# Attention layers on graphs of 64 nodes: VectorE takes the last group's normalisation, and every step list is reordered

### Which function is being tuned?

```python
h = maximum(layernorm(x), 0)                       # x: 128 graphs x 64 nodes x 768
for l in range(2):
    u_left  = h @ (h @ W_left[l].T).T  / sqrt(768)
    u_right = h @ (h @ W_right[l].T).T / sqrt(768)
    u = u_left * (adj_tri + diag_mask) + u_right * adj_tri.T
    e = exp(u) * adj
    ctx = (e / (e.sum(axis=2, keepdims=True) + 1e-10)) @ (h @ W_lin[l].T + b_lin[l])
    mu, sigma = mean(ctx), std(ctx, ddof=1)        # over the 768 features
    h = maximum((ctx - mu) / (sigma + 1e-3) * ln_a[l] + ln_b[l], 0)
out = x + h
```

### What does the change do?

`SHARED_TILES` goes from 2 to 0: no tile is shared any more, and in the last group VectorE centres, scales, shifts, rectifies and adds the residual for all four tiles. Centring becomes a step of its own (`FC`), so that it can stand apart from the rest of `F` in the list. Where the residual of a tile is put, and when it may be loaded, still turns on tile 2 (`APART_FROM`). GpSimd keeps the roots (`CP`). Loading the rows of group 1 gets a step of its own (`XF`). All five lists are reordered, and other weight blocks are split on VectorE: 25 in place of 27.

```diff
-SHARED_TILES = 2
+SHARED_TILES, APART_FROM = 0, 2
-LOW_ON_VECTOR = ((3, 4, 5, 6, 7, 8, 9, 10, 11,), (0, 2, 4, 5, 9, 10,), (2, 3, 6, 7, 8,), (0, 1, 4, 7, 8, 10, 11,))
+LOW_ON_VECTOR = ((0, 5, 6, 7, 8, 9, 10, 11,), (1, 2, 5, 6, 8,), (1, 3, 5, 6, 7, 11,), (0, 1, 6, 7, 9, 10,))
 FIRST_STEPS = """
-    V.0 X.0.1 X.1.1 VD.2 N.0.1 N.1.1 VS.0 X.2.1 N.2.1 V.1 X.3.1 N.3.1 P.0 P.1 P.2 VD.3 V.2 VD.4 M.0.0.2 VS.1 VS.2 X.0.2
-    P.3 M.1.0.2 V.3 X.1.2 VS.3 M.0.2.4 M.1.2.4 VD.5 V.4 VD.6 WL.0 WB.0 V.5 A VS.4 WT.0 WBL.0 VS.5 WA.0 SA.0 SA.1
+    V.0 X.0.1 N.0.1 X.1.1 N.1.1 VS.0 X.2.1 VD.2 P.0 N.2.1 V.1 XF.1 X.3.1 N.3.1 XF.0 WL.0 P.1 VS.1 V.2 VS.2 X.0.2 X.1.2
+    WL.1 VD.3 P.2 P.3 VD.4 M.0.0.2 N.0.2 M.1.0.2 V.3 A M.0.2.4 M.1.2.4 WT.0 XL.2.2 V.4 VD.5 WBL.0 WA.0 WB.0 VD.6
...
 LAST_STEPS = """
-    UC.0 HP.0.2 S.5 U.0 U.1 HA.0.d+b UC.1 EM HP.0.5 HP.0.1 HL.0.11 HP.1.1 HK.0.5 HA.0.c+b HP.0.6 HL.0.12 HK.0.1
-    HA.0.t+b HL.0.22 RES.2 HH.0.11 HK.0.6 FA.1 HP.0.3 EX CP.0 CP.1 EP HH.0.12 HP.0.7 HK.1.1 RES.3 HH.0.22 HP.1.2 HP.0.4
-    FA.3 ET HA.1.d+b HL.0.21 HH.0.21 HH.1.11 CE.0 HK.1.5 CE.1 HK.1.6 C.0 C.1 HL.1.11 F.0 HP.1.5 HP.1.6 HP.1.3 FN.0 F.1
-    HP.1.7 HP.1.4 HA.1.c+b HL.1.12 HH.1.12 HH.1.22 HA.1.t+b HL.1.22 C.2 HL.1.21 FN.1 CP.2 CP.3 FA.2 HH.1.21 CE.2 CE.3
-    FA.0 F.2 FR.0 FR.1 C.3 F.3
+    HP.0.2 UC.0 UC.1 HK.0.5 S.5 HP.0.1 HK.0.1 HK.1.1 EX HH.0.11 HP.0.5 RES.2 U.0 U.1 HA.0.d+b HL.0.11 HK.0.6 EM RES.3
+    HA.0.c+b HA.0.t+b HL.0.12 EP HL.0.22 HH.0.12 HP.1.1 FA.0 HH.0.22 HA.1.d+b CP.0 ET HH.1.11 HH.0.21 HL.1.11 HL.0.21
+    CE.0 HP.0.6 HP.0.3 FA.2 HP.0.7 HK.1.5 HK.1.6 CE.1 HH.1.12 HP.1.2 HP.0.4 HH.1.22 FC.0 F.0 C.0 HA.1.c+b C.1 HP.1.5
+    FC.1 HA.1.t+b HL.1.12 F.1 HL.1.22 HL.1.21 HH.1.21 FA.1 CP.1 CP.2 HP.1.6 CE.2 CE.3 HP.1.3 FC.2 F.2 FC.3 F.3 HP.1.7
+    HP.1.4 C.2 C.3 FA.3 CP.3
...
+                    elif kind == "FC":
+
+                        t = step[1]
+                        row = result(G, t)
+                        dve.wait_ge(c_moments, tile_count(G, t + 1))
+                        dve.wait_ge(c_var, tile_count(G, t + 1))
+                        nc.vector.scalar_tensor_tensor(out=row, in0=row, scalar=mom[:, t, 0:1], in1=vec[:, 1, :],
+                                                       op0=ALU.subtract, op1=ALU.mult).then_inc(f_centred, 1)
                     elif kind == "F":
...
-                        if first == GROUPS - 1:
-                            dve.wait_ge(c_moments, n)
-                            dve.wait_ge(c_var, n)
-                        if not is_shared(G, t):
+                        if first < GROUPS - 1:
                             nc.vector.scalar_tensor_tensor(out=row, in0=row, scalar=mom[:, t, 0:1], in1=vec[:, 1, :],
                                                            op0=ALU.subtract, op1=ALU.mult).then_inc(f_centred, 1)
```

More of the change, by code:

```diff
@@ L92 @@
 FIRST_STEPS = """
-    V.0 X.0.1 X.1.1 VD.2 N.0.1 N.1.1 VS.0 X.2.1 N.2.1 V.1 X.3.1 N.3.1 P.0 P.1 P.2 VD.3 V.2 VD.4 M.0.0.2 VS.1 VS.2 X.0.2
-    P.3 M.1.0.2 V.3 X.1.2 VS.3 M.0.2.4 M.1.2.4 VD.5 V.4 VD.6 WL.0 WB.0 V.5 A VS.4 WT.0 WBL.0 VS.5 WA.0 SA.0 SA.1
-    M.2.0.4 M.3.0.4 S.0 WL.1 V.6 VS.6 WC.0 VD.7 WL.2 N.0.2 XL.2.2 SL.0 WCL.0 VD.8 R.1 R.0 WB.1 WT.1 SY.0 WBL.1 M.4.0.4
-    M.5.0.4 V.7 N.1.2 XL.3.2 VS.7 WA.1 VS.8 WCL.1 R.2 SX.0 VD.9 V.8 R.3 S.1 WC.1 M.6.0.4 WT.2 VD.10 V.9 M.7.0.4 VS.9
-    VS.10 V.10 WB.2 X.2.2 S.2 M.8.0.4 SY.1 VD.11 S.3 X.3.2 VD.12 N.2.2 V.11 WBL.2 RL.1 VS.13 VS.11 M.9.0.4 V.12 VD.13
@@ L98 @@
-    VS.12 VD.14 SL.1 N.3.2 WA.2 WCL.2 WC.2 M.10.0.4 V.13 M.11.0.4 RL.0 RL.3 S.4 V.14 SX.1 VS.14 VL VD.16 RL.2 VD.15
+    V.0 X.0.1 N.0.1 X.1.1 N.1.1 VS.0 X.2.1 VD.2 P.0 N.2.1 V.1 XF.1 X.3.1 N.3.1 XF.0 WL.0 P.1 VS.1 V.2 VS.2 X.0.2 X.1.2
+    WL.1 VD.3 P.2 P.3 VD.4 M.0.0.2 N.0.2 M.1.0.2 V.3 A M.0.2.4 M.1.2.4 WT.0 XL.2.2 V.4 VD.5 WBL.0 WA.0 WB.0 VD.6
+    M.2.0.4 V.5 VS.5 WCL.0 R.1 WC.0 R.0 M.3.0.4 VS.6 WL.2 VD.7 V.6 S.0 M.4.0.4 VD.8 S.1 N.1.2 WB.1 VS.3 WT.1 WBL.1 V.7
+    VS.7 WA.1 VD.9 VS.4 M.5.0.4 VS.8 SA.0 SA.1 WCL.1 SY.0 R.3 V.8 WC.1 VD.10 R.2 M.6.0.4 M.7.0.4 V.9 VD.11 V.10 SX.0
@@ L99 @@
+    SY.1 X.2.2 VS.9 VS.10 N.2.2 SL.0 WT.2 S.2 M.8.0.4 XL.3.2 VD.12 WBL.2 WB.2 VS.12 M.9.0.4 WA.2 VS.11 V.11 WCL.2 RL.1
+    X.3.2 WC.2 V.12 VD.13 S.3 M.10.0.4 VD.14 N.3.2 V.13 S.4 RL.0 M.11.0.4 RL.2 V.14 SX.1 VD.15 SL.1 RL.3 VL VS.13 VD.16
+    VS.14
 """
 PLAIN_STEPS = """
-    TX.1.1 SA.0 HK.0.5 UC.0 UC.1 U.0 U.1 HP.0.2 HA.0.d+b HP.0.5 VX.1 HK.0.1 TX.0.1 EX HA.0.c+b S.5 HP.0.1 EM HP.1.2
-    HK.1.1 HA.1.d+b HP.0.3 HK.0.6 HA.0.t+b HP.1.1 T.0 HP.0.6 SA.1 VX.2 HL.0.22 HH.0.12 TX.3.1 HP.1.4 TL.0 HL.0.11
@@ L105 @@
[L105 to L109, removed]
@@ L110 @@
-    SL.1 VD.12 V.11 VS.13 S.2 M.8.0.4 VD.13 M.9.0.4 FA.3 V.12 VD.14 S.3 V.13 M.10.0.4 M.11.0.4 S.4 VD.15 VS.14 V.14
-    VD.16
+    adj HP.0.2 UC.0 U.0 SA.0 HK.0.5 VS.3 UC.1 HP.0.5 HK.0.1 U.1 EX HK.0.6 HK.1.4 HA.0.d+b HP.1.2 TX.1.1 HH.0.12 S.5
+    HP.0.1 HA.0.c+b HK.1.1 TX.0.1 EP EM HH.0.22 HA.0.t+b HP.0.3 HA.1.d+b HP.1.4 T.0 HP.0.6 VX.1 TX.2.1 HL.0.22 HH.0.11
+    HP.1.1 HP.0.7 SA.1 HK.1.5 T.2 HL.0.11 HL.0.12 TL.0 T.1 HP.1.5 TL.2 ET TX.3.1 HP.0.4 TL.1 HK.1.6 TL.3 T.3 HL.1.11
+    HH.1.11 HP.1.6 HH.1.22 VX.2 VS.4 HA.1.c+b HP.1.3 CP.0 HH.0.21 C.0 HP.1.7 CP.1 HA.1.t+b HH.1.21 HA.1.e+b HH.1.12
@@ L112 @@
+    HL.0.21 HL.1.22 HL.1.21 SL.0 V.3 M.0.0.4 HL.1.12 VX.3 CE.0 CE.1 V.4 M.1.0.4 VD.5 F.0 C.1 M.2.0.4 A SY.0 SX.0 SY.1
+    VS.5 M.3.0.4 VS.6 VD.6 V.5 VD.7 SX.1 V.6 VD.8 F.1 RL.0 S.0 M.4.0.4 M.5.0.4 VS.7 V.7 S.1 VS.8 VD.9 V.8 VD.10 FA.0
+    FA.1 M.6.0.4 VS.9 V.9 VS.10 RL.1 M.7.0.4 CE.2 VD.11 CP.2 F.2 C.2 V.10 VD.12 VS.11 V.11 VD.13 S.2 M.8.0.4 V.12
+    M.9.0.4 C.3 CE.3 F.3 SL.1 RL.3 VD.14 S.3 M.10.0.4 V.13 VS.12 VS.13 FA.2 FA.3 M.11.0.4 RL.2 V.14 CP.3 VD.15 VD.16
+    S.4 VS.14
 """
 CHANGE_STEPS = """
-    TX.1.1 TX.0.1 UC.0 UC.1 HP.0.5 HK.0.5 HK.0.1 T.0 S.5 HK.0.6 HP.0.1 U.0 U.1 HA.0.d+b HA.0.c+b WL.0 EX EP EM TX.3.1
@@ L117 @@
[L117 to L121, removed]
@@ L122 @@
-    S.0 M.4.0.4 VD.8 FA.1 CE.2 VS.5 S.1 M.5.0.4 VS.7 WCL.1 VS.8 V.7 WC.1 WA.1 RL.1 VD.9 F.2 CP.2 V.8 VD.10 M.6.0.4 CE.3
-    VS.9 CP.3 V.9 VD.11 S.2 C.3 V.10 M.7.0.4 M.8.0.4 V.11 F.3 VS.10 S.3 WB.2 RL.2 WT.2 VD.12 WBL.2 FA.2 VD.13 RL.3
-    M.9.0.4 M.10.0.4 VS.11 VS.12 V.12 WCL.2 WC.2 VD.14 FA.3 M.11.0.4 V.13 A V.14 VS.13 VD.15 WA.2 S.4 VX.3 VS.14
+    VX.1 UC.0 UC.1 SA.0 TX.0.1 HK.0.5 TX.1.1 T.0 HP.0.5 U.0 U.1 S.5 HP.0.1 HK.0.1 HK.0.6 HP.0.2 WL.0 EX HA.0.d+b HP.0.3
+    T.3 WL.1 EP HH.0.22 TX.3.1 SL.0 TL.0 SA.1 HK.1.1 EM HP.0.6 HA.0.t+b HP.1.4 HH.0.11 HK.1.4 SL.1 HA.0.c+b HH.0.12
@@ new lines @@
+    TL.3 HP.0.7 T.1 HL.0.22 TX.2.1 VX.3 TL.1 ET HK.1.5 HA.1.d+b T.2 HL.0.11 HL.0.12 CP.0 TL.2 VS.4 HP.1.1 HP.0.4
+    HH.1.11 adj HA.1.e+b HK.1.6 HP.1.2 HA.1.t+b HL.0.21 HL.1.22 SY.0 HA.1.c+b SX.0 HH.1.21 HP.1.5 HL.1.11 HH.0.21
+    HP.1.6 VX.2 HH.1.22 CP.1 V.3 HL.1.21 HH.1.12 WA.0 C.0 HP.1.7 CE.0 SY.1 SX.1 VS.3 HP.1.3 HL.1.12 M.0.0.4 M.1.0.4 V.4
+    CE.1 VD.5 V.5 WT.0 C.1 F.0 F.1 VD.6 C.2 WBL.0 WB.0 WA.1 M.2.0.4 M.3.0.4 V.6 RL.0 VS.5 WT.1 VS.6 WCL.0 VD.7 FA.0
+    FA.1 VS.8 WC.0 CP.2 WB.1 CP.3 S.0 WBL.1 M.4.0.4 M.5.0.4 CE.2 V.7 VD.8 VS.7 WC.1 VS.9 WCL.1 CE.3 VD.9 S.1 V.8
@@ L125 @@
+    M.6.0.4 V.9 C.3 VD.10 M.7.0.4 WL.2 V.10 F.2 F.3 VD.11 S.2 M.8.0.4 WT.2 RL.2 S.3 VS.10 VD.12 WB.2 V.11 VD.13 WA.2
+    WBL.2 VS.11 VS.14 M.9.0.4 RL.1 M.10.0.4 FA.2 VS.12 V.12 WC.2 WCL.2 VD.14 V.13 FA.3 VD.15 S.4 VS.13 A M.11.0.4 V.14
+    RL.3
 """
 NEXT_STEPS = """
-    V.12 FA.3 HP.0.5 SA.0 UC.0 UC.1 S.5 U.0 U.1 VD.14 EM VD.15 HK.0.1 TX.0.1 HP.0.2 HP.1.2 HA.0.d+b HK.0.5 EX HK.0.6
-    TX.3.1 SL.0 FA.0 adj HK.1.1 HP.0.1 VX.1 VX.2 EP HH.0.11 HP.1.1 HA.0.c+b HA.1.d+b VX.3 V.14 TX.2.1 HL.0.11 HH.0.12
@@ L131 @@
[L131 to L135, removed]
@@ L136 @@
-    VD.10 V.13 V.10 V.11 S.2 CE.3 M.8.0.4 VS.10 M.9.0.4 CP.3 SL.1 VS.11 F.2 S.3 F.3 M.10.0.4 M.11.0.4 SY.1 SX.1 S.4
+    HP.0.5 HP.0.2 UC.0 TX.0.1 U.0 U.1 RES.0 UC.1 T.0 V.12 HK.0.1 HK.0.5 HA.0.d+b FA.3 HK.1.1 EX S.5 HP.0.1 HP.1.2
+    TX.2.1 HA.1.d+b EM V.13 T.2 EP VS.13 HK.0.6 HP.1.1 HA.0.c+b TL.2 HH.0.12 HK.1.6 VX.1 VX.2 HP.1.4 TL.0 TX.1.1
+    HA.0.t+b SA.0 HP.0.6 HP.0.3 ET HH.0.22 HH.0.11 HK.1.5 T.3 T.1 HL.0.11 HL.0.12 HP.1.6 SL.0 HL.0.22 VS.12 TX.3.1 VX.3
+    adj TL.3 FA.1 VD.14 FA.0 VD.12 HH.0.21 TL.1 HH.1.11 HK.1.4 HL.1.11 HL.0.21 VS.3 HH.1.12 HH.1.22 V.3 HP.0.7 SY.0
@@ L137 @@
+    SX.0 HA.1.e+b SA.1 HA.1.t+b HP.1.5 VS.4 VD.4 HA.1.c+b HL.1.12 RES.1 HP.0.4 C.0 HP.1.7 HL.1.22 HP.1.3 M.0.0.4
+    M.1.0.4 HH.1.21 HL.1.21 CE.0 C.1 VD.5 V.4 V.5 CE.1 M.2.0.4 M.3.0.4 VD.13 FA.2 VD.6 F.0 C.2 CP.0 VD.7 VS.6 V.6 V.7
+    VS.5 V.14 VD.9 VS.7 VD.8 S.0 M.4.0.4 M.5.0.4 F.1 CE.2 V.8 CP.1 VD.10 VD.16 S.1 M.6.0.4 M.7.0.4 VS.8 VS.9 C.3 VS.10
+    F.2 V.9 V.10 CP.2 VD.11 SL.1 S.2 SY.1 V.11 M.8.0.4 S.3 SX.1 CE.3 M.9.0.4 M.10.0.4 F.3 VS.14 M.11.0.4 CP.3 VD.15
+    VS.11 S.4 A
 """
 LAST_STEPS = """
-    UC.0 HP.0.2 S.5 U.0 U.1 HA.0.d+b UC.1 EM HP.0.5 HP.0.1 HL.0.11 HP.1.1 HK.0.5 HA.0.c+b HP.0.6 HL.0.12 HK.0.1
@@ L446, in apart @@
         def apart(G, t):
```

(8 more changed lines are left out.)

### What does the profiler show before the change?

How to read it: one execution, slowest core, us unless ns; L and a number is a source line. 1 busy time by engine, 2 the same in 40 slices (tenths; PEclk the granted TensorE clock), 3 DMA queues, 4 the chain that set the end, 5 groups by cost and what they waited for, 6 DMA issues and landing times.

```text
span 373.5 us, 5011 instructions; the slowest of 8 cores (366.3 to 373.5 us)
## 1 busy us (share of the span) xinstructions
PE 342.5 (92%) x1727; PEld 298.5 (80%) x1727; DVE 284.2 (76%) x521; ACT 168.7 (45%) x276; POOL 148.8 (40%) x126
## 2 busy tenths in 40 slices
PE   4499899999999999999999899999999999999950
PEld 1397688788888888899988688879988888899940
DVE  2478898977787779348899798767876994667787
ACT  2644484463743244344744363364752232253650
POOL 3530136542075632550596663241064633030181
PEclk9699899999999999999999989999999999999995
DMA  7798976497631348957046988578524535050024
GB/s 180 190 176 150 141 137 209 136 201 148 109 86 43 86 126 169 225 117 109 3 63 107 154 166 176 82 207 148 109 46 151 158 112 170 0 171 14 0 84 170
DMA packets 127608, 46.99 MB, mean 126 GB/s; under 512 B 85536, under 2 KB 122912, under 8 KB 127360
## 3 DMA queue, kind: packets, MB, share of 16 engines
q1 hardware_dynamic: 90128, 28.45, 36.5%
q10 hardware_dynamic: 37456, 18.22, 20.3%
HBM read 35.95 MB, written 8.13 MB: 118 GB/s over the span
## 4 chain that ended last, share of the span: by engine, by line
PE 55%; DVE 12%; DMA 10%; ACT 7%; POOL 6%; issue 5%; SPq 3%; ACTq 1%; DVEq 0%
PE pm L804 28%; PE pu L935 10%; PE pm L935 7%; DMA side<-in_L_gnn_W_left_dram 6%; POOL wr L746 4%; ACT wr L1038 2%; PE pm L823 2%; PE pu L897 2%; DMA side<-in_L_gnn_W_right_dram 2%; PE pc L957 2%; DVE wr L1146 2%; SPq L524 2%; DMA rows<-in_L_gnn_W_lin_dram 2%; PE pc L935 2%; DVE wl L1146 2%
## 5 line engine op out<-in xcount | busy, mean ns | idle before, releaser
L804 PE MATMUL pm<-ht,wr 128*128 128x512 f32 x828 | 197.3, 396 | 4.5 <-DVE gt L1146 2.5
L804 PEld LDWEIGHTS pm<-ht,wr 128*128 128x128 f32 x828 | 156.1, 191 | 38.7 <-DVE gt L1146 4.6
L715 POOL TENSOR_TENSOR rows<-rows 128x384 f32<-128x384 f32 x44 | 49.9, 1152 | 94.7 <-DVE ht L1146 55.0
L1146 DVE TENSOR_TENSOR gt<-pm,gt 128x512 fp32r<-128x512 f32 x48 | 32.7, 684 | 30.9 <-ACT gt L1047 30.8
L1038 ACT CAST wr<-side 128x768 fp32r<-128x768 f32 x40 | 33.3, 833 | 42.5 <-DMA side<-in_L_gnn_W_left_dram 18.1
L746 POOL TENSOR_TENSOR wr<-side,wr 128x768 fp32r<-128x768 f32 x18 | 34.0, 1892 | 43.6 <-ACT wr L1038 43.6
L1047 ACT CAST gt<-pm 128x512 fp32r<-128x512 f32 x48 | 28.0, 582 | 45.8 <-PE pm L804 37.3
L765 POOL TENSOR_TENSOR hs<-rows,hs 128x768 fp32r<-128x768 f32 x16 | 31.7, 2003 | 16.8 <-ACT hs L1006 16.6
L1146 DVE TENSOR_TENSOR wr<-side,wr 128x768 fp32r<-128x768 f32 x22 | 25.5, 1160 | 6.8 <-ACT wr L1038 6.8
L935 PE MATMUL pm<-wl,hs 128*128 128x384 f32 x144 | 27.8, 339 | 0.8 <-DVE wl L1146 0.7
L735 POOL TENSOR_TENSOR col<-col,powers 128x1 f32<-128x1 f32 x16 | 12.3, 771 | 38.8 <-DVE col L1342 20.5
(11 more groups left out here) (134 smaller groups left out, 447.6 us busy)
## 6 DMA issues: line engine op xcount, KB each, us to landing
side<-in_L_gnn_W_left_dram ACTq DMA_DIRECT2D x19, 384.0 KB, 5.1
side<-in_L_gnn_W_right_dram ACTq DMA_DIRECT2D x19, 384.0 KB, 5.3
side<-in_x_dram SPq DMA_DIRECT2D x13, 384.0 KB, 3.6
h_dram<-side SPq DMA_DIRECT2D x12, 384.0 KB, 4.3
rows<-h_dram SPq DMA_DIRECT2D x48, 96.0 KB, 4.7
rows<-in_L_gnn_W_lin_dram SPq DMA_DIRECT2D x40, 96.0 KB, 5.3
rows<-in_L_gnn_W_right_dram ACTq DMA_DIRECT2D x4, 384.0 KB, 3.7
out_dram<-side SPq DMA_DIRECT2D x4, 384.0 KB, 2.6
```

The costliest lines, as they stand in the source:

```text
L715: return nc.gpsimd.tensor_tensor(dst, a, b, op).then_inc(made, 1)
L804: last = nc.tensor.matmul(pm[:, k % M_BANKS, t0 * P:t1 * P], wr[:, k % RING, a, kc, :], ht[:, kc, t0:t1, b, :], start=(kc == 0 and n == 0) ...
L1146: return nc.vector.tensor_tensor(dst, src, hi.bitcast(F32), ALU.subtract)
```

### How long did it take before?

| quantity | value |
| --- | --- |
| time, median of three | 373.41 us (373.34 to 377.37) |
| profiled execution: its own time, and the span of its slowest core | 375.27 us, 373.5 us |
| spans of the eight cores | 366.3 to 373.5 us |
| busy: TensorE / VectorE / ScalarE / GpSimd | 342.5 / 284.2 / 168.7 / 148.8 us |
| mean granted TensorE clock, slowest core | 0.971 |

### What was expected?

TensorE, busy 342.5 of 373.5 us, was taken as the bound, with only its idle time at the two ends to win. 373.4 - 0.8 (end) - 1.2 (start), middle zero, gave 371.4 us, range 367.5 to 375.0 us.

### What happened to the run time?

New time over old: 1.0156, so slower.

The changed kernel is slower: 380.58 us, median of four (377.83 to 382.22), against 373.38 us, median of four (373.34 to 377.37). The ratio, an estimate from the repeated runs and not the quotient of the two medians (1.019), is 1.0156, 95% interval 1.0108 to 1.0203; whether the loss is above 2% stays open. The profiled execution took 379.66 us, with a span of 377.6 us on its slowest core (before: 375.27 us and 373.5 us), and the median core went from 369.3 to 374.0 us.

What follows compares the result with a forecast made beforehand.

Steps and rivals of the forecast that it cites:

- The middle, counted as zero: Between the two ends: TensorE idles little, so the other orders can win or lose a microsecond or two; counted zero.
- The end, -0.8 us: Tail: earlier ReLUs of tiles 0 and 1 save 1.8 us, delay at last splits costs 1.0; net 0.8 less.
- The strongest way to slower: Last group: whole closing of tiles 0 and 1, 6.0 us, delays last splits, only 1.8 us comes back; 377.6 us.
- The start, -1.2 us: Kernel start: normalisation first, first weight split on VectorE; TensorE's first real work 2.3 us earlier, 1.2 us counted.

### Why was the prediction wrong?

The forecast was 371.4 us, 2 us faster, made of three terms: 0.8 us gained at the end, 1.2 us at the start, zero in the middle. The kernel took 380.58 us, a ratio of 1.0156 (1.0108 to 1.0203).

**The main cause** is the new order of the four step lists ahead of the last group's, together with the placement of the splits that belongs to it; no run parts the two. With the last group's part of the change alone the kernel takes as long as before within the noise, a ratio of 1.0008 (0.9977 to 1.0039). With the third and fourth lists (those of groups 1 and 2) put back in the changed kernel the ratio falls from 1.0156 to 1.0072 (1.0040 to 1.0104). The rest lies with the first two lists.

**The middle, counted as zero: the step that failed.** The argument was that TensorE idles little there, so that other orders can win or lose a microsecond or two. Little idle time bounds the gain, not the loss, as a new order can add idle time anywhere. From the first linear part to the last projections the stretches lose 6.4 us in the medians of eight cores, and TensorE's idle time there rises from 2.0 to 7.1 us. The traces and runs show four places.
- In the linear part of group 0, ScalarE's copies of the scores wait behind the issue of a weight load that itself waits for a split on VectorE. With that load issued by SyncE, TensorE's longest step between matmuls there falls from between 1.85 and 3.30 us to between 0.18 and 0.87 us, that part from 27.6 to 26.6 us (before the change: 25.3 us), and the kernel's ratio from 1.0156 to 1.0108 (the intervals overlap).
- In the projections of group 1 TensorE waits 0.8 us for VectorE's split of turned rows, on all eight cores and on none before; the stretch takes 58.0 us in place of 57.1 us. No run takes this wait out.
- The third list leaves the loads of three tiles of turned rows to the next linear part, twelve issues where eight were left before. With the fourth list put back behind those late loads, the ratio rises to 1.0276, with 29.1 us for that part (medians of cores 4 to 7) in place of 24.1 us before; the new fourth list brings it to 25.7 us. With the third list put back instead, the new fourth list still takes 25.3 us there.
- In the projections of group 2 a context product waits 1.6 us for VectorE; when the split was moved ahead, the wait went to VectorE's clearing of the next context bank (1.4 us). With the third list put back the stretch takes 59.7 us in place of 60.3 us (cores 4 to 7), within the scatter of the cores. Which part of VectorE's order there costs the time stays open.

**The end, -0.8 us: right in its way, with one size off.** The last context product came 0.4 us later (forecast: 1.0 us), as 27.0 + 3.3 us against 27.4 + 2.5 us from the start of group 3's linear part; the stretch behind it shrank from 12.3 to 10.6 us, by 1.7 us (forecast: 1.8 us). Net 1.3 us gained in the traces; the time of the kernel with this part alone (1.0008, 0.9977 to 1.0039) does not show it. The strongest way to slower that was named, the closing of tiles 0 and 1 delaying the last splits by 6.0 us, did not happen: that its 377.6 us lie near the measured time is chance.

**The start, -1.2 us: a smaller gain on the median core, and by another way.** TensorE's first real work was to come 2.3 us earlier and the projections 1.2 us. The first work did come 2.8 us earlier, as did ScalarE's normalisation (10.15 us against 12.98 us on the slowest cores). But the split that follows on GpSimd now runs beside VectorE's small instructions, one of which lasts 1.75 us on all eight cores in place of 0.16 us; ScalarE waits for it, and the first projection starts at 19.5 us on the median core, where before it started at 18.6 us. The projections of group 0 then run in 59.4 us in place of 60.7 us, although TensorE stands 1.8 to 2.0 us in them behind another such instruction, so the first linear part starts 0.4 us earlier. Why they are shorter no run shows, so what is left of this gain is luck.

### What carries over to other kernels?

Where an engine is busy nearly all the time (here 342.5 of 373.5 us), its idle time limits what a reordering can win but says nothing of what it can lose; cost a new order by its hand-offs, stretch by stretch. Look also at what runs beside an instruction in the new order: a small one that TensorE's path hangs on took over ten times as long here. An engine that issues loads does its own work in the same order: here a load whose buffer was still in use held up ScalarE's copies behind it. Two lists that meet at a boundary are a pair: here one list put back by itself made the kernel slower than both the old pair and the new one.

### What did the runs show of the hardware?

VectorE's instruction on 128x1 elements with two inputs in the on-chip memory took 0.16 us alone and 1.75 us when it started at 15.76 us, 0.06 us after a split on GpSimd (15.70 to 17.50 us); it ended with it, at 17.51 us. The Trainium skill, "SBUF — State Buffer", section "Who interferes with whom", says that a VectorE instruction with two such inputs contends with a GpSimd instruction that reads that memory, and that the one issued second is blocked until the first is finished. The trace agrees, with 1.75 us against 0.16 us for the same instruction.

In the changed kernel it comes three times on every core, at about 16, 65 and 78 us, with 1.75 to 1.83 us each; before, none of the eight such instructions of any core took over 0.16 us. A large instruction is held too: in the linear part of group 0 a VectorE split on 128x768 elements that started 0.06 us after a GpSimd split took 2.63 us, the one before it 0.95 us.

A wait of 2.96 us in the linear part of group 0 cost TensorE more than its length: the granted clock was 0.50 (1.2 GHz) for the next 5.9 us, in which it ran 18 matmuls where the next 5.7 us had 34. The four cores that waited so long took 28.8 to 30.2 us for that part; the four that waited 1.5 to 1.6 us in the same place kept a granted clock of 1.00 and took 26.4 us.
